# The experts' second layer streams tokens past its weights in rounded halves, with the result on features

### Which function is being tuned?

```python
logits = h @ gate_w + gate_b
topv, topi = jax.lax.top_k(logits, TOPK)
gw = jax.nn.softmax(topv, axis=-1)
ew = jnp.sum(jax.nn.one_hot(topi, E, dtype=h.dtype) * gw[..., None], axis=1)
hid = jax.nn.relu(jnp.einsum('td,edf->etf', h, W1) + b1[:, None, :])
out_e = jnp.einsum('etf,efd->etd', hid, W2) + b2[:, None, :]
moe = jnp.einsum('etd,te->td', out_e, ew)
return x + moe.reshape(B, S, D)
# and behind it: x = _layernorm(x + block(x))
```

### What was edited?

The second layer is turned round: its weights are loaded (128 hidden units x 128 features), and the hidden tile moves past them, 448 tokens at a time, so that the result has features on partitions. Weights and hidden tiles are split as in the first layer, and each product is three `float32r` matmuls. A hidden tile is cut by VectorE (`hm`); its leading half is copied by ScalarE for three tiles of four and by VectorE for the fourth (`hh`), and the remainder is subtracted by GpSimd for two tiles and by VectorE for two (`hl`). The second layer's weights are split once an expert. The experts' weights of the tokens are now needed along the free dimension: they are stored to memory and loaded back as rows, spread over all partitions (`ewB`), and VectorE multiplies and adds in two instructions of 448 columns. The sum is transposed back at the end (`rows_again`, `last_sums`). The turns of the last two experts alternate by chunk; GpSimd does the last scaling for all chunks but the last. The loops over experts are written out.

```diff
+def turn_of(n):
+    return (n // CH, n % CH) if n < (NE - 2) * CH else (NE - 2 + n % 2, (n - (NE - 2) * CH) // 2)
+def out_bank(n):
+    return (5, 6, 7)[n] if n < 3 else 5 + (n + 1) % 2
...
+            def weights_of_tokens(e):
+                sp.dma_start(ewB[:, e % 2, :], ewk[e].unsqueeze(0).broadcast_to([128, NTOK])).then_inc(m_ewb[e % 2], 16)
+            sp.wait_ge(m_ewe, CH)
+            sp.dma_start(ewk, ewT).then_inc(m_ewk, 16)
+            sp.wait_ge(m_ewk, 16)
+            weights_of_tokens(0)
+            weights_of_tokens(1)
+            for e in range(2, NE):
+                sp.wait_ge(m_w[e % 2], 32 * (e // 2))
+                sp.wait_ge(m_wl, e - 1)
+                sp.wait_ge(m_w2l, e - 1)
+                expert(e, e % 2)
+                sp.wait_ge(m_acc, (e - 1) * CH)
+                weights_of_tokens(e)
...
-            def lower(e, u):
+            def lower(e):
+                u = e % 2
                 pool.wait_ge(m_wm, e + 1)
-                if past(e, 2):
+                if e >= 2:
                     pool.wait_ge(m_hid, CH * FC * (e - 1))
                 else:
                     pool.wait_ge(c_hs, NT)
                 nc.gpsimd.tensor_tensor(w1l[:, u, :], w1r[:, u, :], w1m[:, u, :], ALU.subtract).then_inc(m_wl, 1)
+                pool.wait_ge(m_w2m, e + 1)
+                if e >= 2:
+                    pool.wait_ge(m_out, CH * (e - 1))
+                nc.gpsimd.tensor_tensor(w2l[:, u, :], w2r[:, u].rearrange("p c d -> p (c d)"), w2m[:, u, :], ALU.subtract).then_inc(m_w2l, 1)
+            def rstd_last(c):
+                four = slice(4 * c, 4 * c + 4)
+                pool.wait_ge(f_mv, 4 * (c + 1))
+                nc.gpsimd.tensor_tensor(gs[:, 1, four], gt[:, 1, four, 1], eps_ln[0:TP, :].broadcast_to([TP, 4]), ALU.add).then_inc(f_ln, 1)
+                pool.wait_ge(f_ln, c + 1)
+                nc.gpsimd.tensor_tensor(gs[:, 2, four], gs[:, 1, four], minus_half[0:TP, :].broadcast_to([TP, 4]), ALU.pow).then_inc(f_rs, 1)
+                pool.wait_ge(f_rs, c + 1)
+                for i in range(4 * c, 4 * c + 4 if c < CH - 1 else 4 * c):
+                    nc.gpsimd.tensor_scalar(acc[:, i, :], acc[:, i, :], gt[:, 1, i, 0:1], gs[:, 2, i:i + 1],
+                                            ALU.subtract, ALU.mult).then_inc(f_y, 1)
+            def remainder_pool(n):
+                for f in range(2):
+                    pool.wait_ge(m_hm, FC * n + f + 1)
+                    if n >= 2:
+                        pool.wait_ge(m_out, n - 1)
+                    nc.gpsimd.tensor_tensor(hl[:, n % 2, f, :], hid[:, n % 2, f, :], hm[:, f, :], ALU.subtract).then_inc(m_hlp, 1)
...
-            def upper_act(e, u):
+            def upper_act(e):
+                u = e % 2
                 act.wait_ge(s_prep_ev, 4)
-                if past(e, 2):
+                if e >= 2:
                     act.wait_ge(m_relu, CH * FC * (e - 1))
-                nc.scalar.copy(b1e[:, u, :], b1T[:, bass.ds(e * FC, FC)]).then_inc(m_b1, 1)
+                nc.scalar.copy(b1e[:, u, :], b1T[:, e * FC:(e + 1) * FC]).then_inc(m_b1, 1)
                 act.wait_ge(m_wm, e + 1)
-                if past(e, 2):
+                if e >= 2:
                     act.wait_ge(m_hid, CH * FC * (e - 1))
                 else:
                     act.wait_ge(c_hs, NT)
                 nc.scalar.copy(w1h[:, u, :], w1m[:, u, :]).then_inc(m_wh, 1)
-            def hidden_act(e, u, c):
-                n = e * CH + c
+            def upper_act2(e):
+                u = e % 2
+                act.wait_ge(m_w2m, e + 1)
+                if e >= 2:
+                    act.wait_ge(m_out, CH * (e - 1))
+                nc.scalar.copy(w2h[:, u, :], w2m[:, u, :]).then_inc(m_w2h, 1)
+            def hidden_act(n):
+                e, c = turn_of(n)
+                act.wait_ge(m_b1, e + 1)
                 for f in range(FC):
-                    if f == 0:
-                        act.wait_ge(m_b1, e + 1)
-                        if past(n, 2):
-                            act.wait_ge(m_out, n - 1)
+                    if n >= 2:
+                        act.wait_ge(m_hm, FC * (n - 2) + f + 1)
+                        if f < 2:
+                            act.wait_ge(m_hlp, 2 * (n - 2) + f + 1)
+                        else:
+                            act.wait_ge(m_hld, 2 * (n - 2) + f - 1)
                     act.wait_ge(m_hid, n * FC + f + 1)
-                    nc.scalar.activation(hid[:, c % 2, f, :], ps[:, 1 + f, 0:CW], ACT.Relu,
-                                         bias=b1e[:, u, f:f + 1]).then_inc(m_relu, 1)
+                    nc.scalar.activation(hid[:, n % 2, f, :], ps[:, 1 + f, 0:CW], ACT.Relu,
+                                         bias=b1e[:, e % 2, f:f + 1]).then_inc(m_relu, 1)
+            def leading_act(n):
+                for f in range(3):
+                    act.wait_ge(m_hm, FC * n + f + 1)
+                    if n >= 2:
+                        act.wait_ge(m_out, n - 1)
+                    nc.scalar.copy(hh[:, n % 2, f, :], hm[:, f, :]).then_inc(m_hha, 1)
+            def second_bias_act(c):
+                act.wait_ge(m_b2, c + 1)
+                nc.scalar.copy(accT[:, c * CW:(c + 1) * CW], ps[:, 0, 0:CW]).then_inc(m_acc0, 1)
...
-            def upper(e, u):
-                dve.wait_ge(m_w[u], 16 * (e - u) + 32)
-                if past(e, 2):
+            def upper(e):
+                u = e % 2
+                dve.wait_ge(m_w[u], 32 * (e // 2) + 32)
+                if e >= 2:
                     dve.wait_ge(m_wh, e - 1)
                     dve.wait_ge(m_wl, e - 1)
+                    dve.wait_ge(m_w2h, e - 1)
+                    dve.wait_ge(m_w2l, e - 1)
                 dve.tensor_scalar(w1m[:, u, :].bitcast(I32), w1r[:, u, :].bitcast(I32), UPPER, None,
                                   ALU.bitwise_and).then_inc(m_wm, 1)
+                dve.tensor_scalar(w2m[:, u, :].bitcast(I32), w2r[:, u].rearrange("p c d -> p (c d)").bitcast(I32), UPPER, None,
+                                  ALU.bitwise_and).then_inc(m_w2m, 1)
+            def split(n):
+                for f in range(FC):
+                    dve.wait_ge(m_relu, FC * n + f + 1)
+                    if n >= 1:
+                        if f < 3:
+                            dve.wait_ge(m_hha, 3 * (n - 1) + f + 1)
+                        else:
+                            dve.wait_ge(m_hhd, n)
+                        if f < 2:
+                            dve.wait_ge(m_hlp, 2 * (n - 1) + f + 1)
+                        else:
+                            dve.wait_ge(m_hld, 2 * (n - 1) + f - 1)
+                    dve.tensor_scalar(hm[:, f, :].bitcast(I32), hid[:, n % 2, f, :].bitcast(I32), UPPER, None,
+                                      ALU.bitwise_and).then_inc(m_hm, 1)
+                if n >= 2:
+                    dve.wait_ge(m_out, n - 1)
+                for f in range(2, FC):
+                    dve.wait_ge(m_hm, FC * n + f + 1)
+                    dve.tensor_tensor(hl[:, n % 2, f, :], hid[:, n % 2, f, :], hm[:, f, :], ALU.subtract).then_inc(m_hld, 1)
+                dve.tensor_copy(hh[:, n % 2, 3, :], hm[:, 3, :]).then_inc(m_hhd, 1)
...
-            def last_norm(c):
+            def last_sums(c):
                 four = range(4 * c, 4 * c + 4)
+                dve.wait_ge(f_tr, c + 1)
+                t = acc[:, 4 * c:4 * c + 4, :]
+                dve.tensor_tensor(t, t, ps[0:TP, 7 * (c % 2), :].rearrange("p (i d) -> p i d", d=D), ALU.add).then_inc(f_add, 1)
+                dve.wait_ge(f_add, c + 1)
                 for i in four:
-                    dve.wait_ge(m_acc, 4 * ((NE - 1) * CH + c + 1))
                     dve.bn_stats(stats[:, 6 * i:6 * i + 6], acc[:, i, :]).then_inc(f_st, 1)
                 for i in four:
                     dve.wait_ge(f_st, i + 1)
                     dve.bn_aggr(gt[:, 1, i, 0:2], stats[:, 6 * i:6 * i + 6]).then_inc(f_mv, 1)
-                for i in four:
-                    dve.wait_ge(f_mv, i + 1)
-                    dve.wait_ge(f_rs, c + 1)
-                    dve.tensor_scalar(acc[:, i, :], acc[:, i, :], gt[:, 1, i, 0:1], gs[:, 2, i:i + 1],
-                                      ALU.subtract, ALU.mult).then_inc(f_y, 1)
-            def weigh(e, c):
-                n = e * CH + c
+            def weigh(n):
+                e, c = turn_of(n)
+                cs = slice(c * CW, (c + 1) * CW)
                 dve.wait_ge(m_out, n + 1)
-                if past(n, CH):
-                    dve.wait_ge(m_acc, 4 * (n - 3))
-                for k in range(4):
-                    t = acc[:, 4 * c + k, :]
-                    dve.scalar_tensor_tensor(t, ps[0:TP, 5 + c % 2, k * D:(k + 1) * D],
-                                             ew[:, 4 * c + k, bass.ds(e, 1)], t, ALU.mult, ALU.add).then_inc(m_acc, 1)
+                if c == 0:
+                    dve.wait_ge(m_ewb[e % 2], 16 * (e // 2 + 1))
+                if n >= 1:
```

(226 more changed lines are left out.)

### What did one profiled run look like?

One profiled execution on the slowest core, in us unless ns is written; L12 is line 12 of the kernel. 1 busy time (PEld: TensorE's weight loads), 2 busy tenths in 40 slices (PEclk: granted clock), 3 DMA queues, 4 the chain that ended last, 5 costly groups with the idle time before them and its releaser, 6 DMA issues. The chain is left out here.

```text
span 911.1 us, 17898 instructions
## 1 busy us (share of the span) xinstructions
PE 788.7 (87%) x7084; PEld 593.2 (65%) x7084; DVE 571.1 (63%) x1068; ACT 265.7 (29%) x484; POOL 331.4 (36%) x420
## 2 busy tenths in 40 slices
PE   6889899898989968987899898568776999999995
PEld 3679786645444347964555556346545999999995
DVE  6546889998998964646767764487784421122225
ACT  3900000000000014523434444234444334444441
POOL 7214656665665734830112112245554000000002
PEclk9856989999999998979999999687895999999998
DMA  3000000000000057043778850000000000000001
GB/s 74 1 1 1 1 1 1 0 1 1 0 0 1 0 122 157 23 111 91 165 192 191 165 136 2 1 1 1 1 0 1 2 24 24 25 23 23 23 0 40
DMA packets 26613, 37.08 MB, mean 41 GB/s; under 512 B 12355, under 2 KB 21237, under 8 KB 26547
## 3 DMA queue, kind: packets, MB, share of 16 engines
q1 hardware_dynamic: 26547, 36.16, 17.0%
HBM read 34.32 MB, written 1.84 MB: 40 GB/s over the span
## 5 line engine op out<-in xcount | busy, mean ns | idle before, releaser
L407 POOL TENSOR_TENSOR early<-R 128x128 f32<-128x128 f32 (+6 forms) x112 | 169.0, 1509 | 121.4 <-DVE R L866 117.9
L1234 PE MATMUL ps<-early,head_win 128*128 128x64 f32 (+6 forms) x448 | 136.6, 433 | 13.9 <-DVE R L819 13.0
L1224 PE MATMUL ps<-R,blockones 128*128 128x8 f32 (+54 forms) x440 | 123.4, 407 | 17.8 <-DVE R L795 12.2
L1224 PEld LDWEIGHTS ps<-R,blockones 128*128 128x128 f32 x440 | 78.6, 215 | 59.3 <-DVE R L795 38.7
L1424 PE MATMUL ps<-w2r,R 128*112 128x128 f32 x1024 | 116.9, 273 | 0.0
L1424 PEld LDWEIGHTS ps<-w2r,R 128*112 128x112 f32 x1024 | 115.9, 177 | 1.4
L1234 PEld LDWEIGHTS ps<-early,head_win 128*128 128x128 f32 x448 | 80.9, 215 | 50.9 <-POOL early L407 18.7
L685 ACT ACTIVATE R<-ps,b1e 128x448 f32<-128x448 f32 x128 | 78.6, 635 | 110.7 <-PE ps L1411 110.7
L1115 DVE SCALAR_TENSOR_TENSOR v_nat<-ps,ew,v_nat 112x128 f32<-112x128 f32 x128 | 36.0, 344 | 113.8 <-PE ps L1424 104.1
L866 DVE TENSOR_TENSOR R<-R 128x16 f32<-128x16 f32 (+54 forms) x110 | 87.3, 794 | 4.0 <-DVE R L860 0.3
L860 DVE TENSOR_TENSOR R<-ps,R 128x16 f32<-128x16 f32 (+54 forms) x110 | 67.8, 616 | 24.1 <-PE ps L1224 23.9
(11 more groups left out here) (244 smaller groups left out, 1205.4 us busy)
## 6 DMA issues: line engine op xcount, KB each, us to landing
R<-in_ctx SPq DMA_DIRECT2D x16, 1344.0 KB
qtr<-qkeep SPq DMA_DIRECT2D x64, 56.0 KB, 3.9
R<-in_ctx SPq DMA_DIRECT2D x16, 156.0 KB
w1r<-in_L_ffn_W SPq DMA_DIRECT2D x8, 256.0 KB, 2.7
w2r<-in_L_ffn_W SPq DMA_DIRECT2D x8, 256.0 KB, 3.3
res<-in_x SPq DMA_DIRECT2D x1, 896.0 KB, 6.4
qkeep<-qx SPq DMA_DIRECT2D x8, 112.0 KB, 2.2
out<-v_nat SPq DMA_DIRECT2D x4, 224.0 KB, 2.5
```

Source lines behind the costliest of these rows:

```text
L407: nc.gpsimd.tensor_tensor(o, K[:, bs, 0:W], Q[:, bs, t:t + 1].broadcast_to([128, HB, W]), ALU.mult).then_inc(s_Tq, 1)
L1224: mm = pe.matmul(ps[:, 2 * half + c, 0:GB * t], blockones[:, :], Tw[:, half, c * GB * t:(c + 1) * GB * t], start=True, stop=True)
L1234: mm = pe.matmul(ps[:, 4 + 2 * half + c, 0:GB * W], head_win[:, (7 - t % T8) * H:(15 - t % T8) * H], Tq[:, half, t % 2, c * GB * W:(c + 1) ...
```

### How fast was the old version?

| what | value |
|---|---|
| time, median of 3 runs | 910.83 us (909.68 to 916.69) |
| the profiled execution: its own time | 912.8 us |
| its span, granted clock | 911.1 us, 0.914 |
| TensorE busy over the span | 788.7 us (87%) |
| VectorE busy | 571.1 us (63%) |
| GpSimd busy | 331.4 us (36%) |
| ScalarE busy | 265.7 us (29%) |

### What was expected?

TensorE was taken to bound the experts' stage; a turn would fall from 5.93 to about 5.15 us, gaining 25 us, less some 4 us in the last turns and about 1.5 us in the tail: net about 21 us, 890 us, range 872 to 912.

### Did it help?

New time over old: 1.0487, so slower.

The changed kernel takes 955.92 us (953.11 to 959.69, 4 runs) against 911.6 us before (4 runs): ratio 1.0487, 95% interval 1.0453 to 1.052. It is slower by 44 us. The profiled execution has a span of 954.0 us.

The account below looks back on a forecast made before the run.

Parts of the forecast that it names:

- the forecast of 5.15 us a turn: Experts' stage: three engines within 0.4 us of one another, a hand-off per tile, no full overlap; about 5.15 us a turn.
- TensorE's part: Experts' turn: 12 matmuls of 2.44 us replace the second layer's 3.49 us; TensorE needs 4.88 us instead of 5.93 us.
- VectorE's work was priced at 4.5 us a turn: Experts' turn: four cuts and a copy at 0.37 us, two subtractions and two weighing steps at 0.60 us, weight cuts 0.21 us.
- 0.21 us a turn: Experts' stage: a turn's share of VectorE's weight cuts, put at 0.21 us within VectorE's 4.5 us.
- Some 4 us lost: Last eight turns: layer norm's sums under the matmuls take VectorE over its 4.9 us; some 4 us lost.
- 1.5 us in the tail: Kernel's tail: a transpose and an addition more, about 1.5 us.
- 25 us less 4 and 1.5: Whole kernel: gain of 25 us in the turns, some 4 us lost in the last eight, about 1.5 us in the tail.
- The start was said to change little: Kernel's start, waiting for the gate: claimed to change little against the tail's about 1.5 us.
- The strongest way to a slower result: Experts' turns: VectorE's waits and sharing with GpSimd give 6.3 us or more; about 930 us; slower by over 1%: 0.13.
- Its second half: Experts' stage, within the way to about 930 us: TensorE, now interrupted, falls from the full clock.

### Why was the prediction wrong?

It said 890 us, 21 us less; the kernel takes 956 us, 44 us more, a ratio of 1.0487. The main cause is that VectorE and GpSimd block each other at the memory. VectorE's cut of a hidden tile (the mask that makes its leading half) takes 0.39 us, but when it starts during one of GpSimd's subtractions, it stands still until that is done. This happened to two of the four cuts of a plain turn (one expert and 448 tokens, 32 turns in all): 3.2 us for 1.29 us. The 18 turns in the middle took 116.6 us, where the forecast of 5.15 us a turn gives 92.7 us. With all subtractions given to VectorE the kernel took 914.1 us. The order of GpSimd's program in the last turns is the second cause: mended alone, it gave 14.5 us back.

- **TensorE's part was right.** The prediction put a turn's 24 matmuls at 4.88 us instead of 5.93 us. With GpSimd's subtractions left out, and so two of four remainders missing from the sum, the 18 middle turns took 4.82 us each with TensorE busy throughout, and the kernel 892.3 us. The saving exists; it was covered.
- **The step that failed: VectorE's work was priced at 4.5 us a turn from rows of before, scaled by columns.** Those rows were taken while GpSimd was mostly idle in that stage (2.54 us of 40 us). The single instructions were right wherever GpSimd was still (cut 0.39 us, subtraction 0.57 us, multiplication by the experts' weights 0.61 us). With GpSimd subtracting, a plain turn took 5.69 us, and with the splits of weights 6.40 us in the mean, for 5.15 us expected: VectorE, and not TensorE, bounded the turn. The splits were priced by VectorE's two cuts alone, 0.21 us a turn; they cost 0.71 us a turn, since GpSimd's subtraction of the weights also held VectorE's two subtractions of a turn, 3.30 us for 1.15 us. Three runs show that it is the block: giving VectorE all four subtractions, more work on the full engine, made its plain turn 4.85 us and the kernel 914.1 us; letting GpSimd subtract unused data beside that, with nobody waiting, brought the plain turn to 6.36 us and the kernel to 960.0 us; leaving GpSimd's subtractions out gave the 892.3 us.
- The Trainium skill's page "SBUF — State Buffer", section "Who interferes with whom", states this as a rule: a VectorE instruction in a two-port mode, or with two inputs in SBUF, contends with a GpSimd instruction that reads SBUF (the memory of the tiles), and whichever issues first shuts the other out for the whole instruction. The traces agree: a cut that started 0.14 us behind a GpSimd subtraction ended 0.25 us after that one's end. A multiplication with one input in PSUM, which holds TensorE's results, ran beside GpSimd's subtraction of weights and kept 0.61 us, while the addition of two SBUF tiles behind it took 1.06 us for 0.62 us (both in the run without GpSimd's subtractions of hidden tiles). In which mode the cut ran, no trace shows.
- **"Some 4 us lost" in the last eight turns, and 1.5 us in the tail, was far too little.** From the weighing of turn 23 on (VectorE's product of a turn's result and the expert's weights) the end took 75.6 us for 54.2 us. The prediction looked at VectorE's sums and not at GpSimd's program, where the scaling of a finished chunk stood ahead of the next turn's remainders; VectorE was idle for 5.85 us at a time. With the scaling moved one turn later and nothing else changed, the kernel took 941.4 us. The forecast's own terms, 25 us less 4 and 1.5, give 19.5 us and not 21; that is small beside the rest.
- **The start was said to change little; it lost 11.7 us** by turn 5. The trace shows the first layer 3.3 us later (700.20 for 696.92; it began between 697.9 and 702.0 us in the four variants of the experiments, so this part moves with the stages ahead), the gate's weights ready 6.2 us later (behind a turn's cuts and subtractions on VectorE), and the first weighing at 738.3 for 720.0 us, behind 6.5 us of storing the weights and loading them as rows. No run took these apart. With GpSimd's subtractions left out, turn 5 was still 5.0 us late.
- **The strongest way to a slower result was the right one.** It named VectorE's sharing with GpSimd and 6.3 us a turn; the mean was 6.40 us. It got too small a chance, and its 930 us left out the start and the end. Its second half, TensorE's clock, did not set the time in the middle: the granted clock was 0.91 there, and VectorE was busy for 39.8 of 40 us. In the last turns it cost time: three times TensorE had stood idle for 6 us and more, its granted clock was then 0.50 to 0.57, and 12 second-layer matmuls on the chain that ended last took 4.49, 4.82 and 4.46 us for 2.44 us. That is some 6 us, an estimate from these four times.

With VectorE doing all remainders the kernel only equals the one before (ratio 1.0016, interval 0.9988 to 1.0043): the 18 middle turns gain 7.4 us and the end 1.9 us, and the late start costs 9.4 us (turn 5 weighed at 759.5 us).

### What carries over to other kernels?

When work moves to VectorE and GpSimd at once, add their times where they meet in memory, and don't take each engine's sum by itself: a duration read while the other engine was idle is a lower bound. A full busy row of VectorE is no proof of work; compare the same instruction's shortest and longest duration and look at what GpSimd ran between. And before an engine in program order gets a step that waits for the end of a chain, look at what stands behind it: put such a step behind the work that others wait for.

### What did the runs show of the hardware?

- Blocked time counts as busy: cuts of one shape took 0.383 to 1.357 us in the middle of the experts, and VectorE's row read 39.8 of 40 us.
- The block depends on the operands. While GpSimd subtracted, VectorE's cut (one input, SBUF to SBUF) stood still, and so did its subtraction of two SBUF tiles (two took 3.04 us for 1.15 us); a multiplication with one input in PSUM, beside GpSimd's subtraction of weights, kept 0.61 us.
- It works the other way too: GpSimd's scaling of 112 x 128 took 0.793 us in the mean in the changed kernel, where VectorE was idle beside it, and 1.271 us with all remainders on VectorE, which was busy beside it.
- Moving work from GpSimd to VectorE, the full engine, made VectorE's turn shorter: its plain turn fell from 5.68 to 4.85 us with two subtractions more.
